# t stored to the output during the convolutions, and the states added to it in memory by accumulating transfers

**Profiler page.** How to read it: one execution, slowest core, us unless ns; L and a number is a source line. 1 busy time by engine, 2 the same in 40 slices (tenths; PEclk the granted TensorE clock), 3 DMA queues, 4 the chain that set the end, 5 groups by cost and what they waited for, 6 DMA issues and landing times.

```text
span 1365.8 us, 21790 instructions
## 1 busy us (share of the span) xinstructions
PE 1257.2 (92%) x6288; PEld 1149.5 (84%) x6288; DVE 1024.3 (75%) x1465; ACT 803.6 (59%) x1521; POOL 607.4 (44%) x551
## 2 busy tenths in 40 slices
PE   5999999999999999999999999999996999999600
PEld 5999999999999999999999999999995666555300
DVE  5587877777777877787777777787778989877860
ACT  3556565665555555556566555555553998888500
POOL 3554454555454545445455545445542003540343
PEclk9999999999999999999999999999997999999855
DMA  8444444444444544556555555565434993997089
GB/s 132 68 75 72 72 83 72 72 77 76 71 75 82 83 79 81 94 94 106 94 94 98 102 94 97 101 111 108 79 72 83 212 200 95 263 287 202 24 266 322
DMA packets 366571, 155.98 MB, mean 114 GB/s; under 512 B 355872, under 2 KB 356800, under 8 KB 363712
## 3 DMA queue, kind: packets, MB, share of 16 engines
q1 hardware_dynamic: 365408, 154.97, 55.8%
q10 hardware_dynamic: 1120, 0.50, 0.2%
HBM read 78.35 MB, written 77.07 MB: 114 GB/s over the span
## 4 chain that ended last, share of the span: by engine, by line
PE 90%; issue 4%; POOL 3%; DVE 1%; DMA 1%; ACT 1%; POOLq 0%; SPq 0%; DVEq 0%; ACTq 0%
PE bank L492 61%; PE bank L562 16%; POOL wxB L770 2%; PE bank L515 2%; PE bank L525 2%; PE bank L516 2%; PE bank L526 2%; PE bank L530 2%; PE bank L532 2%; PE bank L531 2%; DMA work<-x 1%; POOL operands L734 0%; POOL extra L762 0%; DVE extra L925 0%; POOLq L87 0%
## 5 line engine op out<-in xcount | busy, mean ns | idle before, releaser
L492 PE MATMUL bank<-operands 128*128 128x392 f32 (+2 forms) x4608 | 893.0, 347 | 2.0 <-POOL operands L719 2.0
L492 PEld LDWEIGHTS bank<-operands 128*128 128x128 f32 x4608 | 843.8, 189 | 9.2 <-issue 2.4
L919 DVE RECIPROCAL extra<-extra 128x392 f32<-128x392 f32 x128 | 332.4, 2597 | 188.3 <-ACT extra L666 188.2
L734 POOL TENSOR_TENSOR operands<-extra,operands 128x392 fp32r<-128x392 f32 x128 | 138.9, 1085 | 304.3 <-ACT operands L649 304.3
L638 ACT ACTIVATE work<-bank,extra 64x56 f32<-64x56 f32 (+2 forms) x192 | 110.5, 576 | 165.3 <-PE bank L492 164.9
L649 ACT ACTIVATE extra<-bank 128x392 f32<-128x392 f32 x128 | 63.7, 497 | 206.0 <-PE bank L526 206.0
L734 POOL TENSOR_TENSOR operands<-work,operands 128x392 fp32r<-128x392 f32 x128 | 132.2, 1033 | 110.8 <-DVE operands L896 110.8
L726 POOL TENSOR_TENSOR operands<-work,operands 128x392 fp32r<-128x392 f32 (+1 forms) x128 | 126.4, 987 | 95.8 <-ACT operands L638 94.2
L719 POOL TENSOR_TENSOR operands<-work,operands 128x392 fp32r<-128x392 f32 x128 | 120.5, 964 | 12.7 <-ACT operands L622 12.7
L891 DVE SCALAR_TENSOR_TENSOR work<-extra,work 128x392 f32<-128x392 f32 x128 | 111.8, 873 | 13.3 <-DVE extra L884 10.6
L943 DVE SCALAR_TENSOR_TENSOR bank<-wxA,extra,bank 128x196 f32<-128x196 f32 (+1 forms) x194 | 104.5, 568 | 15.1 <-PE bank L562 6.6
(11 more groups left out here) (94 smaller groups left out, 1289.8 us busy)
## 6 DMA issues: line engine op xcount, KB each, us to landing
work<-x SPq DMA_DIRECT2D x64, 392.0 KB, 6.4
t_scratch<-work SPq DMA_DIRECT2D x256, 98.0 KB, 2.4
wx_scratch<-work SPq DMA_DIRECT2D x256, 98.0 KB, 2.4
extra<-t_scratch SPq DMA_DIRECT2D x40, 392.0 KB, 8.0
wxA<-wx_scratch SPq DMA_DIRECT2D x16, 784.0 KB, 6.8
wxB<-wx_scratch SPq DMA_DIRECT2D x16, 784.0 KB, 30.9
out<-wxA SPq DMA_DIRECT2D x32, 392.0 KB, 7.0
out<-wxB SPq DMA_DIRECT2D x32, 392.0 KB, 6.0
```

The source lines that it names most:

```text
L492: mm = pe.matmul(o[:, a - first:b - first, :], wk[:, n_conv, half, blk, dx, :], src[:, rows, dx:dx + W], start=(n == 0), stop=(n == last))
L734: pool.tensor_tensor(lo[:, n, :], whole[:, n, :], f32(hi[:, n, :]), ALU.subtract).then_inc(signal, 1)
L919: dve.reciprocal(rs_t[:, k % 2, :], sd_t[:, k % 2, :]).then_inc(rs_done, 1)
```

**Starting point.**

| what | before |
|---|---|
| time, median of 3 runs | 1366.05 us (1365.11 to 1368.51) |
| span of the profiled execution, which is its own time | 1365.8 us |
| TensorE (PE), busy | 1257.2 us, 92% |
| VectorE (DVE), busy | 1024.3 us, 75% |
| ScalarE (ACT), busy | 803.6 us, 59% |
| GpSimd (POOL), busy | 607.4 us, 44% |
| DMA, all queues | 155.98 MB, mean 114 GB/s |

**Task.**

```python
x = x + conv_block(group_norm(x))             # two 3x3 convolutions with batch norm, relu, residual
t = to_tokens(x)                              # 3136 tokens of 64 channels for each image
t = t + sparse_attn(ln_t(t), k, v)            # the kernel adds one vector over the channels for each half of the tokens
wx = batch_norm(ln_t(t) @ W.T)                # statistics over all tokens of all images
y[0] = 0
y[n + 1] = sigmoid(wx[n] + y[n] @ V.T)        # a recurrence over the tokens
out = from_tokens(t + y[1:])
```

**Change tried.** Each chunk of t is stored a second time in the first part, to the output tensor. A slot now holds images 2n and 2n + 1, so that the channels of both are 128 rows in a row in memory, and wx comes back in one transfer over 128 partitions for each slot. The staged loads of t, the additions on GpSimd and VectorE and the stores by SP are gone: once a stream of a group is compared, GpSimd issues two accumulating transfers for each of its slots, which add the states to what the output holds. The waits for the reuse of a t buffer count both stores.

```diff
@@ -69,10 +69,6 @@
 PE_UNROLL = 3
 HANDOVER_TOL = 2.0 ** -17
 UNIT = STOK // 2
-AHEAD_SLOTS = range(FIRST_SLOTS, 2 * FIRST_SLOTS)
-STAGED_UNITS = [(n, h) for n in range(SLOTS_ALL) if n not in AHEAD_SLOTS for h in range(2)]
-AHEAD_UNITS = [(n, h) for n in AHEAD_SLOTS for h in range(2)]
-FIRST_UNITS = 2 * FIRST_SLOTS
 UNITS = 2 * SLOTS_ALL
 OPERAND_WORDS = 2 * (PAIRS + ODD_PAIRS) * PW + 2 * 2 * 2 * 3 * P + 8 * CN + 4 * P
 WORK_WORDS = SLOTS_W * STOK - OPERAND_WORDS
...
@@ -227,7 +220,8 @@
         x_view = x.rearrange("b c (i r) w -> b r c i w", r=2)
         t_view = t_dram.rearrange("b c (i r) w -> b r c i w", r=2)
         wx_view = wx_dram.rearrange("b c (i r) w -> b r c i w", r=2)
-        t_flat, wx_flat, out_flat = (d.rearrange("b c h w -> b c (h w)") for d in (t_dram, wx_dram, out))
+        out_view = out.rearrange("b c (i r) w -> b r c i w", r=2)
+        t_flat, wx_flat, out_flat = (d.rearrange("b c h w -> (b c) (h w)") for d in (t_dram, wx_dram, out))
         FILLED = 10
         U_LAG, V_LAG, T_LAG, WX_LAG = 2, 2, 1, 3
         DRAIN = 4
@@ -288,8 +282,9 @@
         halves = [slice(n * C, (n + 1) * C) for n in range(2)]
-        def image_of(slot, half):
-            return slot // SLOTS_W * 2 * SLOTS_W + half * SLOTS_W + slot % SLOTS_W
+        def pair_of(flat, slot):
+            return flat[bass.ds(slot * P, P), :] if not isinstance(slot, int) else flat[slot * P:(slot + 1) * P, :]
         def slots_of(slot, n=1):
@@ -299,11 +294,6 @@
         def unit_of(unit):
             slot, h = unit
             return slots_of(slot)[:, h * UNIT:(h + 1) * UNIT]
-        def ahead(unit):
-            slot, h = unit
-            return unit_of((slot - AHEAD_SLOTS[0], h))
         def segments(grp, stream):
@@ -353,6 +343,7 @@
                     if k < SLOTS:
                         sp.wait_ge(t_done, g + 1)
                         store(t_t, t_view, it, k, t_out)
+                        store(t_t, out_view, it, k, t_out)
                         if k % CPI == CPI - 1 and not last:
                             load_x(it * UNROLL + k // CPI + UNROLL, k // CPI)
                     if began(it, k, U_LAG) and k - U_LAG < SLOTS:
@@ -362,18 +353,13 @@
                         if isinstance(it, int) and it == TURNS // 2 and k < CPI:
                             for c in range(2):
                                 sp.wait_ge(wx_out[c], 32 * CHUNKS // 4)
-                        n = k // CPI
-                        load_half(wxA, (it - TURNS // 2) * 2 + n // 2, n % 2, wx_flat,
-                                  (it - TURNS // 2) * 2 + n // 2, wx_inA)
-            def load_half(t, at, half, flat, image, signal):
-                sp.dma_start(t[halves[half], bass.ds(at * STOK, STOK)],
-                             flat[image + half * SLOTS_W, :, :]).then_inc(signal, 16)
-            def load_slot(t, at, flat, image, signal):
-                for half in range(2):
-                    load_half(t, at, half, flat, image, signal)
+                        if k // CPI % 2:
+                            slot = (it - TURNS // 2) * 2 + k // CPI // 2
+                            load_slot(wxA, slot, wx_flat, slot, wx_inA)
+            def load_slot(t, at, flat, slot, signal):
+                sp.dma_start(t[:, bass.ds(at * STOK, STOK)], pair_of(flat, slot)).then_inc(signal, 16)
             half_turns = TURNS // 2
             turn(0, False)
@@ -386,57 +372,11 @@
             for c in range(2):
-                sp.wait_ge(t_out[c], 32 * CHUNKS // 2)
                 sp.wait_ge(wx_out[c], 32 * CHUNKS // 2)
             sp.wait_ge(w_ready, 1)
             for n in range(SLOTS_W):
-                load_slot(wxB, n, wx_flat, image_of(SLOTS_W + n, 0), wx_inB)
-            def load_t(k):
-                slot, h = STAGED_UNITS[k]
-                for half in range(2):
-                    sp.dma_start(stage[halves[half], k % 2, :],
-                                 t_flat[image_of(slot, half), :, h * UNIT:(h + 1) * UNIT]).then_inc(t_in[k % 2], 16)
-            def store_out(unit, signal):
-                slot, h = unit
-                for half in range(2):
-                    sp.dma_start(out_flat[image_of(slot, half), :, h * UNIT:(h + 1) * UNIT],
-                                 unit_of(unit)[halves[half], :]).then_inc(signal, 16)
-            def load_ahead(n):
-                sp.wait_ge(o_slot[n], 64)
-                load_slot(wxA, n, t_flat, image_of(AHEAD_SLOTS[n], 0), t_ahead[n])
-            load_t(0)
-            load_t(1)
-            for k in range(FIRST_UNITS):
-                sp.wait_ge(o_pool, k + 1)
-                store_out(STAGED_UNITS[k], o_slot[k // 2])
-                load_t(k + 2)
-                if k % 2 and k > 1:
-                    load_ahead(k // 2 - 1)
-            load_ahead(FIRST_SLOTS - 1)
-            by_pool, by_dve = FIRST_UNITS, 0
-            for k in range(UNITS - FIRST_UNITS):
-                if by_pool - FIRST_UNITS < (k + 1) * (len(STAGED_UNITS) - FIRST_UNITS) // (UNITS - FIRST_UNITS):
-                    sp.wait_ge(o_pool, by_pool + 1)
-                    store_out(STAGED_UNITS[by_pool], o_out)
-                    if by_pool + 2 < len(STAGED_UNITS):
-                        load_t(by_pool + 2)
-                    by_pool += 1
-                else:
-                    sp.wait_ge(o_dve, by_dve + 1)
-                    store_out(AHEAD_UNITS[by_dve], o_out)
-                    by_dve += 1
-            for n in range(FIRST_SLOTS):
-                sp.wait_ge(o_slot[n], 64)
-            sp.wait_ge(o_out, 32 * (UNITS - FIRST_UNITS))
+                load_slot(wxB, n, wx_flat, SLOTS_W + n, wx_inB)
+            sp.wait_ge(o_out, 16 * UNITS)
             sp.wait_ge(flag_done, 1)
             failed = sp.value_load(flag, min_val=0, max_val=1)
@@ -762,21 +702,19 @@
                 pool.tensor_tensor(assumed, assumed, segments(grp, stream)[:, :, 0:SEGS[grp] - 1, SEG[grp] - 1],
                                    ALU.subtract).then_inc(checked, 1)
-            def add_staged(k, compared):
-                place = unit_of(STAGED_UNITS[k])
-                pool.wait_ge(t_in[k % 2], 32 * (k // 2 + 1))
-                pool.wait_ge(checked, compared)
-                pool.tensor_tensor(place, place, stage[:, k % 2, :], ALU.add).then_inc(o_pool, 1)
-            for s in range(len(GROUPS[0])):
-                compare(0, s)
+            def add_to_out(slot):
                 for h in range(2):
-                    add_staged(2 * s + h, s + 1)
-            for s in range(len(GROUPS[1])):
-                compare(1, s)
-            for k in range(FIRST_UNITS, len(STAGED_UNITS)):
-                add_staged(k, len(GROUPS[0]) + len(GROUPS[1]))
+                    pool.dma_start(pair_of(out_flat, slot)[:, h * UNIT:(h + 1) * UNIT], unit_of((slot, h)),
+                                   accum_op=ALU.add).then_inc(o_out, 16)
+            for c in range(2):
+                pool.wait_ge(t_out[c], 64 * CHUNKS // 2)
+            for grp, streams in enumerate(GROUPS):
+                for s, (slot, n) in enumerate(streams):
+                    compare(grp, s)
+                    for k in range(n):
+                        add_to_out(slot + k)
         @block.vector
@@ -886,7 +824,7 @@
                         dve.wait_ge(s_done, g)
                         n = (k - 1) % 2
                         if not (isinstance(it, int) and it == 0 and k - 1 < 2):
-                            dve.wait_ge(t_out[n], ((g - 1) - n) * 16)
+                            dve.wait_ge(t_out[n], ((g - 1) - n) * 32)
                         need(dve, t_l, g - 2)
                         dve.scalar_tensor_tensor(grid(t_t[:, n, :]), grid(s_t[:, n, :]), att[:, head:head + 1],
                                                  chunk_of(x_t, (k - 1) // CPI % UNROLL, cc),
@@ -945,7 +883,7 @@
             dve.wait_ge(w_ready, 1)
             for grp, streams in enumerate(GROUPS):
-                dve.wait_ge((wx_inA, wx_inB)[grp], 32 * SLOTS_W)
+                dve.wait_ge((wx_inA, wx_inB)[grp], 16 * SLOTS_W)
                 warm_up = (STATES[grp], WARM, WARM_UNROLL, SEG[grp] - WARM)
                 real = (STATES[grp] + WARM, SEG[grp], STEP_UNROLL, 0)
@@ -959,11 +897,6 @@
             for s in range(len(GROUPS[1])):
                 dve.wait_ge(y_ready[s], STATES[2])
             dve.wait_ge(checked, len(GROUPS[0]) + len(GROUPS[1]))
-            for unit in AHEAD_UNITS:
-                place = unit_of(unit)
-                dve.wait_ge(t_ahead[unit[0] - AHEAD_SLOTS[0]], 32)
-                dve.tensor_tensor(place, place, ahead(unit), ALU.add).then_inc(o_dve, 1)
             gaps = [states[:, :, 1:SEGS[grp]] for grp, states in enumerate(before)]
             for gap in gaps:
...
```

More of the change, by code:

```diff
@@ L217, in build_program @@
         checked, verdict_done = sem("handovers_compared"), sem("verdict_steps")
[L218 to L221, removed]
+        o_out = sem("added_to_out")
         count_ps, flag_done = sem("ok_counted"), sem("flag_done")
@@ L984, in _ @@
```

(4 more changed lines are left out.)

**Outcome.** The kernel now needs 1.7% more time.

The kernel after takes 1391.04 us (median of 4 runs, 1390.3 to 1391.59) against 1366.64 us before (median of 4 runs; the 1366.05 us of the table is that of 3 of them): a ratio of 1.0173, 95% interval 1.0159 to 1.0188, so 24.4 us slower. Its profiled execution spans 1388.5 us.

What follows compares the result with a forecast made beforehand. TensorE was taken to bound the convolutions and second scan, accumulating transfers the tail. From 1284 us, 2 us to issue, 80 us of adds, 3 us of landing and 1 us for the second store gave 1370 us, range 1334 to 1418 us.

Steps and rivals of the forecast that it cites:

- slower as the likeliest outcome: Whole kernel: slower by over 0.3% was given 0.49, faster by over 0.3% 0.37, within 0.3% 0.14.
- a rate of 140 GB/s: Tail: if two reads and the write cannot be overlapped, the tail takes 115 us and the kernel ends at 1405 us.
- the convolutions would hide the second store of t: Convolutions: TensorE sets the time, the queue keeps up with 25.7 MB more in 224-byte pieces; 1 us added.
- the first group's adds would fit under the second scan: Second scan, 107.47 us of TensorE: the first group's six slots, 9.6 MB, fit under it, leaving 16.06 MB afterwards.
- an add would run at half the rate of a plain transfer: Tail: paying for reads of state and stored t leaves half of 420 GB/s, 76 us for 16.06 MB.
- gaps would cost only about 4 us: Tail: the 76 us of adds at half rate become some 80 us with gaps.
- the adds might run at full rate, 1328 us in all: Tail: second read hidden, adds at 420 GB/s take 38 us instead of 80, kernel ends at 1328 us.

**Why the prediction had the direction but not the size, and why the kernel is slower.**

The forecast was 1370 us, with a range of 1334 to 1418 us and slower as the likeliest outcome; 1391.04 us was measured, 24.4 us above the kernel before where the forecast had about 4. That 1391 us lies within the range is luck: the range reached up for a rate of 140 GB/s, which no full slice of the tail shows (198 GB/s and more), and the room left for it was filled by gaps that the forecast had hardly counted.

**The main cause.** The loss lies in the tail, from the first comparison after the second scan (1282.22 us, before 1282.70 us) to the end: 106.3 us against 83.1 us. In it 16.06 MB of states are added to the output. An accumulating transfer moves them at about 210 GB/s, half the rate of a store: with the accumulation alone taken out, so that the same transfers from GpSimd overwrote the output, the best slices went from 216 to 428 GB/s, the DMA engines were busy for 36.7% of the 109 us from 1280 us on in place of 78.6%, and the kernel took 1333.55 us. On top of that, the transfers' queue at GpSimd has room for about three adds in its 1024 bytes of scratch memory, and the DMA engines run nearly dry each time before it is filled again (37 to 67 GB/s); with 2048 bytes and the adds kept, the kernel took 1374.2 us. So the 24.4 us split into 16.8 us that the larger queue gives back and 7.6 us that stay. With plain stores and 4096 bytes it took 1328.6 us, 38 us less than before, but that kernel leaves out the addition of t and is no replacement.

**That the convolutions would hide the second store of t** (1 us was allowed for it): right. The DMA share of a convolution stretch (500 to 540 us) rose from 0.46 to 0.57, TensorE stayed busy for all of it, and the tail's first comparison started at 1282.22 us, before at 1282.70 us. The 1 us was not needed.

**That the first group's adds would fit under the second scan**: right. That scan takes 107.48 us as before, and in the 111 us from 1171 us the DMA engines are busy for 0.24 of the time with the adds left over from the first group.

**That an add would run at half the rate of a plain transfer**, 76 us for 16.06 MB if each operand's read is paid: right in size. 16.06 MB at 210 GB/s is 76 us, and the slices without a gap show 198 to 216 GB/s. The Trainium skill, Collectives: The Full Stack, section "The bandwidth ceiling: the fold count and why AG ≠ RS ≠ AR", states that an add in the DMA path needs two source reads, which halve the rate; the 210 GB/s of the adds and the 420 GB/s of plain traffic in these traces agree with the halving. That the second read is the cause is not shown alone: no run read twice without adding, and the profile's page does not book it (52.66 MB read from memory in the whole kernel, of which the loads of x and wx are 51.4 MB). What fits it is that an add also takes twice the room in the queue, three transfers in 1024 bytes against seven plain ones.

**That gaps would cost only about 4 us**: this step failed. The term of the sum was 80 us for the adds with their gaps; the data of the tail moved from 1284.3 to 1386.4 us, 102 us, so the gaps took some 26 us beside the 76 us of adds. The 4 us stood without a row, and the kernel before has no transfer issued by GpSimd from which to read them. Here GpSimd spent 74.8 us of the tail waiting to issue, mostly three transfers went out between two long waits, and the rate fell to 37 to 67 GB/s before each filling. With the scratch memory doubled to 2048 bytes the kernel took 16.8 us less (1374.2 us), and its tail 90.6 us in place of 106.3 us. With 4096 bytes it took 1372.86 us, but the tail was the same, 90.3 us: the profiled execution had gained 2 us before 30 us, at a higher granted clock of TensorE (1.00, its level of 2.4 GHz, in place of 0.83 from 20 to 30 us). The Trainium skill, DMA: Bandwidth & Descriptors, section "SWDGE vs HWDGE vs iDMA", says that GpSimd writes descriptors into rings in the on-chip memory, from which the DMA engines draw; that the time fell when that memory was doubled agrees with it.

**That the adds might run at full rate, 1328 us in all**: wrong as a forecast of this kernel, and close to what plain stores with 4096 bytes took, 1328.6 us. Against the adds with 4096 bytes (1372.86 us) that run prices the add at 44.3 us. The 1328 us, though called the strongest way to the other side, also lay outside the range, which began at 1334 us.

**Transfers over 128 partitions**, which the prediction left out, moved no time that shows. The load of wxB ran at 411 to 444 GB/s in its full slices, where the kernel before, with 64 partitions in each transfer, shows 205 to 225 GB/s; but it lies under the first scan, which TensorE sets in both kernels (busy 62.8 of the 63 us from 1054 us in each). The transfers before, from 1050 us in 40 slices of 7.9 us, and after, from 1050 us in 40 slices of 3 us:

```profile
GB/s 52 225 205 219 211 206 221 210 212 96 0 0 134 274 222 275 268 299 244 331 244 336 252 326 249 198 13 0 0 0 51 209 278 337 167 329 358 326 352 237
...
GB/s 51 0 313 411 444 413 440 424 432 424 432 424 64 0 0 0 0 0 0 0 0 0 0 0 0 0 0 0 0 0 0 165 208 221 205 39 187 187 212 160
```

The last slices of the second row, from 1143 us, are the first adds, already at some 210 GB/s where no gap lies.

**What to carry to other kernels.**

An accumulating transfer saves the load and the engine's addition, but here kept the DMA engines busy for twice the time of a store (78.6% against 36.7% of the same stretch): where the tail is bound by transfers, count its bytes at half the rate before trading loads and adds for it. When GpSimd issues transfers back to back, look at its "issue" waits and at the slices between them: dips that fall together with its issues point to a queue that is too small. Here 1024 bytes more of scratch memory were worth 16.8 us, and another 2048 bytes nothing that the tail shows. A transfer hidden under a stage that TensorE sets, such as the second store of t, here cost nothing that the traces show (the tail began at 1282.22 us, before at 1282.70 us).

**What the runs showed of the hardware.**

- Adds in memory went at 196 to 221 GB/s in slices without a gap, plain stores through the same queue at up to 428 GB/s, with the same 2880 packets and 16.06 MB.
- In 1024 bytes of scratch memory GpSimd's queue took about three adds of 784 KB or seven plain stores; in 2048 bytes seven adds. With adds and 1024 bytes it was not topped up in time: the next batch went out when the rate had already fallen to 37 to 67 GB/s. With 4096 bytes the tail of adds took as long as with 2048 (90.3 and 90.6 us).
- Loads of wx over 128 partitions ran at 411 to 444 GB/s, those over 64 partitions, issued in halves, at 205 to 225 GB/s. No run separated this from the new pairing of the images.
